# Decoder layer with an RWKV-6 recurrence on eight cores: junk matmuls put between TensorE's steps, and the mixing rows normalised ahead of the core's own rows

## The chip, the cores and the metric

The kernel runs on all 8 cores of one Trainium2 chip. Each core takes one batch entry (256 tokens of 128 channels) and the cores don't talk to each other. The metric is the device time of one execution, in microseconds, of the slowest core. A profile shows each core's span, from its first to its last instruction.

## What is computed

One layer adds three blocks to x: a mixing block with a recurrence, a cross-attention block and a mixture of 16 experts. The change touches only the first block. Cut to what matters there:

```python
x_last = jnp.concatenate([jnp.zeros_like(x[:, :1]), x[:, :-1]], axis=1)
b_a = x_last - x
xx = x + b_a * miu_x
h = jnp.tanh(xx @ A).reshape(5, B * T, 32)
miu = jnp.einsum('smk,skc->smc', h, Bp).reshape(5, B, T, C) + lam
x5 = x[None] + b_a[None] * miu
w_in, k_in, v_in, r_in, g_in = (x5[0], x5[1], x5[2], x5[3], x5[4])
w = td_miu + jnp.tanh(w_in @ tdA) @ tdB
k = k_in @ Wk.T * jnp.exp(jnp.minimum(w, 0.0))
v = v_in @ Wv.T
r = r_in @ Wr.T
g = jnp.tanh(g_in @ Wg1) @ Wg2
y = wkv6(r, k, v, w, u)
```

x here is the layer's input after a layer norm. The reshape of h mixes tokens of all batch entries, so a core needs rows of x that are not its own (the "mixing rows", three tiles) beside its own 256 rows (two tiles). `wkv6` is a recurrence over the 256 tokens for each of two heads.

## The kernel before

Everything is one program per engine, written out by hand in the order in which the engine runs it; semaphores tie the engines together. SyncE issues all loads in one queue (line 296 on: mixing rows `xmix`, `early` with the identity, the shift matrix and A, own rows `xnat`, then the weights). GpSimd loads a small index row `turn` on its own queue (line 315).

The stretch that the change touches runs as follows.

1. TensorE runs ten junk matmuls (`warm(10, 7)`, 512 columns each, bfloat16, line 908), then loads the index row into its registers (line 914), then waits for the normalised mixing rows.
2. VectorE takes statistics of the mixing rows (lines 519, 523, 528), GpSimd raises the variance to the power -0.5 (line 325, buffer `rstd`), and VectorE normalises (`normed`, line 541, buffer `xn`). In VectorE's order the statistics of the own rows, which wait for their load (`dve.wait_ge(d_x, 16)`), stand ahead of the first `normed`.
3. For each of three mixing tiles TensorE transposes (line 921) and multiplies by the shift matrix (line 923). ScalarE copies the transpose (`xmT`, line 385) and VectorE combines both into `xx` (`mix_input`, line 572). `coefficients(q)` (lines 930 and 931) multiplies by A, and ScalarE takes the tanh (`tanh_of`, line 394, buffer `hT`, 15 instructions). Between `coefficients(0)` and `coefficients(1)` TensorE transposes the own rows (line 936), copied to `xT` at line 581.
4. Five projections `miu(W_)`, `miu(R_)`, `miu(K_)`, `miu(G_)`, `miu(V_)` (line 942) multiply a 32-row slice of `hT`, at an offset from the index row, by Bp. Between them stand the two halves of the decay's first product (tdA, lines 949 and 953), its second (tdB, line 958), the receptance (Wr, line 960) and the key (Wk, line 962). VectorE forms `mixed` (line 590) and `x5` (line 596).
5. The recurrence is done in levels 0 to 6 and a last one. `level(j)` (line 978) is two fp32 products with a query side `rp` and a key side `kq`; after each, VectorE scales `rp` (line 631) and GpSimd scales `kq` (line 349) for the next level, and VectorE writes the scores into `at` under a mask (line 642). Other products stand between the levels (lines 988, 991, 993, 998, 1005, 1008).

After the levels come the output of the block, the cross-attention and the experts, which the change leaves as they are.

The junk matmuls read one column of zeros, spread over the operand's shape, and write to a PSUM bank that holds nothing yet. Nobody waits for them, but they stand in TensorE's order:

```python
def warm(n, b, width=512):
    for _ in range(n):
        t.matmul(bank[b][:, 0:width], junk[:].to_broadcast([P, P]), junk[:].to_broadcast([P, width]), start=True, stop=True)
```

Of the kernel before, what the change touches and what calls it, by code (L numbers as in the profile page):

```python
# [90 lines left out]
def decoder_layer(nc, xmix_d, early_d, turn_d, x_d, bp_d, proj_d, ints_d, post_d, ctxT_d, wffn_d, out_d):  # L91
# [4 lines left out]
    with ExitStack() as stack:  # L96
# [147 lines left out]

        MIU = [bank[b][:, 0:S] for b in (0, 1, 7, 5, 0)]
        MIXED = (W_, R_, K_, G_, V_)
        HB = (7, 4, 2)
        Y = (4, 5)  # L250
        OT = ((2, 3), (4, 5))
        FIN = (7, 6)
# [59 lines left out]
        @block.gpsimd  # L312
        def _(pool):
            g = nc.gpsimd
            pool.dma_start(turn[:], turn_d).then_inc(d_turn, 16)
            g.memset(neghalf[:], -0.5).then_inc(init_p, 1)
            g.memset(xT[:, 0:1], 0.0).then_inc(init_p, 1)
            g.memset(rp[:], 0.0).then_inc(init_p, 1)
            g.memset(at[:], 0.0).then_inc(init_p, 1)

            def norm_rstd(n, first, tiles):

                t = slice(first, first + tiles)
                pool.wait_ge(ln_ve, n + 1)
                g.tensor_tensor(rstd[:, t], ve[:, t], neghalf[:, t], ALU.pow).then_inc(ln_rstd, 1)  # L325

            pool.wait_ge(init_p, 4)
            norm_rstd(0, LN_MIX, 1)
            norm_rstd(1, LN_MIX + 1, MT - 1)
            norm_rstd(2, LN_OWN, NK)  # L330


            pool.wait_ge(dec_done, 1)
            pool.wait_ge(k_done, 1)
            for j in range(LEVELS - 1):
                h = 1 << j
                if j > 0:
                    pool.wait_ge(tot_up, j)
                if j < LEVELS - 2:
                    tv = tot[j][:].rearrange("p (n two) -> p n two", two=2)  # L340
                    g.tensor_tensor(tot[j + 1][:], tv[:, :, 0], tv[:, :, 1], ALU.mult).then_inc(tot_up, 1)  # L341
                for k in range(NK if j < LEVELS - 2 else 1):
                    kv = even(kq[:, tile(k)], h)
                    pool.wait_ge(lv[k], j + 1)
                    if j == 0:
                        pool.wait_ge(kq0_done, 1)
                    if j > 0:
                        pool.wait_ge(kq_up[k], j)
                    g.tensor_tensor(kv, kv, bc(total(j, k)[:, :, 1], [P, HD // h, h]), ALU.mult).then_inc(kq_up[k], 1)  # L349

            def low(first, last):

                for e in range(first, last):
                    pool.wait_ge(wh_done, e - WHOLE + 1)
                    g.tensor_tensor(wl[:, e - WHOLE], wffn[:, e, 0:2 * C], wh[:, e - WHOLE].bitcast(F32), ALU.subtract).then_inc(wl_done, 1)  # L355

            low(WHOLE, 5)

            for k in range(NK):
                t = slice(k * NH, (k + 1) * NH)  # L360
                pool.wait_ge(gn_ve, k + 1)
                g.tensor_tensor(grs[:, t], gve[:, t], neghalf[:, t], ALU.pow).then_inc(gn_rstd, 1)
            low(5, 8)
            norm_rstd(3, LN_X, NK)
            low(8, EX - 2)
            for h in range(NK):
                norm_rstd(4 + h, LN_F + h, 1)
            low(EX - 2, EX)

            for i in range(NSIDE):  # L370
                pool.wait_ge(ys_act, NK * (i + 1))
                if i > 1:
                    pool.wait_ge(side_done, i - 1)
                if i > 0:
                    a = ys[:, 0] if i == 1 else side[:]
                    g.tensor_tensor(side[:], a, ys[:, i], ALU.add).then_inc(side_done, 1)

        @block.scalar
        def _(act):
            a = nc.scalar  # L380
            act.preload_act_table(ACT.Exp)
            for k in range(MT):
                act.wait_ge(mix_pe, k + 1)
# [131 lines left out]
        def _(dve):  # L515
            v = nc.vector

            def row_stats(i, src):
                v.bn_stats(stats[:, i, :], src).then_inc(ln_st, 1)
# [34 lines left out]
            for t in range(1, MT):  # L554
                mean_variance(LN_MIX + t)
            with_eps(LN_MIX + 1, MT - 1)
            dve.wait_ge(d_x, 16)
            for t in range(NK):
                row_stats(LN_OWN + t, own(t))
            normed(0, LN_MIX, 1, mix)  # L560
            for t in range(NK):
                mean_variance(LN_OWN + t)
            with_eps(LN_OWN, NK)
            normed(1, LN_MIX + 1, MT - 1, lambda t: mix(1 + t))

            def mix_input(k):

                slots = SLOTS[k]
                dve.wait_ge(mixT_done, k + 1)
                n = len(slots)  # L570
                per_slot = lambda ap: ap.rearrange("p (s q) -> p s q", s=n)
                v.scalar_tensor_tensor(per_slot(xx[:, slots[0] * SRC:(slots[-1] + 1) * SRC]), per_slot(bank[3 + k][:, 0:n * SRC]),
                                       col["miu_x"], per_slot(xmT[:, k, 0:n * ROWS])[:, :, 1:], ALU.mult, ALU.add).then_inc(xx_done, 1)

            mix_input(0)
            normed(2, LN_OWN, NK, own)
            mix_input(1)
            mix_input(2)

            dve.wait_ge(own_pe, 1)  # L580
# [321 lines left out]
        def _(pe):  # L902
            t = nc.tensor

            def warm(n, b, width=512):

                for _ in range(n):
                    t.matmul(bank[b][:, 0:width], junk[:].to_broadcast([P, P]), junk[:].to_broadcast([P, width]), start=True, stop=True)  # L908

            pe.wait_ge(junk_done, 1)  # L910
            warm(10, 7)

            pe.wait_ge(d_turn, 16)
            turn0 = pe.value_load(turn[0:1, 0:1], min_val=0, max_val=NS - 1)
            turns = [(turn0 + s * (B * S % NS)) % NS for s in ORDER]
            pe.wait_ge(d_early, 16)


            for k, slots in enumerate(SLOTS):
                pe.wait_ge(ln_xn, k + 1)  # L920
                t.transpose(bank[k][:, 0:P], xn[:, LN_MIX + k, :], ident)
                c = slice(slots[0] * SRC, (slots[-1] + 1) * SRC)
                t.matmul(bank[3 + k][:, 0:len(slots) * SRC], xn[:, LN_MIX + k, :], shift[:, c], start=True, stop=True).then_inc(mix_pe, 1)

            def coefficients(q):
                s0, s1 = PROJECTED[q]
# [3 lines left out]
                t.matmul(b[:, 0:n], A[:, 0:P], xx[:, s0 * SRC:s1 * SRC], start=True, stop=True)  # L930
                t.matmul(b[0:LR, S:S + n], A[:, P:GR], xx[:, s0 * SRC:s1 * SRC], start=True, stop=True).then_inc(h_pe, 1)  # L931

            coefficients(0)
            pe.wait_ge(ln_xn, LN_X)
            for k in range(NK):
# [5 lines left out]
            def miu(p):  # L941
                t.matmul(MIU[p], bp[:, p, :], hT[:, p, bass.ds(turns[p], S)], start=True, stop=True).then_inc(miu_pe, 1)  # L942

            pe.wait_ge(d_bp, 16)
            pe.wait_ge(h_done, 1)
            miu(W_)
            pe.wait_ge(own_done, 1)
            pe.wait_ge(d_proj, 16)
            t.matmul(bank[3][0:TDR, 0:S], W["tdA"], xT[:, 1:], start=True, stop=False)
            pe.wait_ge(h_done, 2)  # L950
            miu(R_)
            pe.wait_ge(mixed_done, W_ + 1)
            t.matmul(bank[3][0:TDR, 0:S], W["tdA"], mixed[:, W_], start=False, stop=True).then_inc(w1_pe, 1)
            miu(K_)
            pe.wait_ge(h_done, 3)
            miu(G_)
            pe.wait_ge(w1_done, 1)
            t.matmul(bank[3][:, S:2 * S], W["tdB"][0:TDR], w1[:], start=True, stop=True).then_inc(w2_pe, 1)  # L958
            pe.wait_ge(x5_dve, 1)
            t.matmul(bank[4][:, 0:S], W["WrT"], x5[:, R_], start=True, stop=True).then_inc(r_pe, 1)  # L960
            pe.wait_ge(x5_dve, 2)
            t.matmul(bank[6][:, 0:S], W["WkT"], x5[:, K_], start=True, stop=True).then_inc(k_pe, 1)
            miu(V_)
# [16 lines left out]
            def keys(part):  # L980
# [2 lines left out]
                c = slice(part * S, (part + 1) * S)  # L983
                return t.matmul(bank[6][:, c], mqT[:], ctxT[:, c], start=True, stop=True)

            level(0)
            pe.wait_ge(wq_step, 3)
            t.matmul(bank[6][:, 0:C], W["wk"], wqc[:], start=True, stop=True).then_inc(mq_pe, 1)
            level(1)
            pe.wait_ge(x5_dve, 3)  # L990
            t.matmul(bank[7][:, 0:S], W["Wg1"][:, 0:P], x5[:, G_], start=True, stop=True)
            level(2)
            t.matmul(bank[7][0:LR, S:2 * S], W["Wg1"][:, P:GR], x5[:, G_], start=True, stop=True).then_inc(g1_pe, 1)
            level(3)

            pe.wait_ge(ruk_done, 1)
            for k in range(NK):
                last = t.matmul(bank[4][:, k * NH:(k + 1) * NH], ruk[:, tile(k)], W["hsel"], start=True, stop=True)
            last.then_inc(ds_pe, 1)
            level(4)  # L1000

            pe.wait_ge(wv_step, 3)
            pe.wait_ge(mixed_done, NS)
            for k in range(NK):
                t.matmul(bank[5][:, tile(k)], xT[:, 1 + k * P:1 + (k + 1) * P], WvTc[:], start=k == 0, stop=False)
            level(5)
            for k in range(NK):
                last = t.matmul(bank[5][:, tile(k)], mixed[:, V_, tile(k)], WvTc[:], start=False, stop=k == NK - 1)
            last.then_inc(v_pe, 1)
            level(6)  # L1010
            pe.wait_ge(g1_done, 1)
            t.matmul(bank[7][:, 0:S], W["Wg2a"], g1a[:], start=True, stop=False)
# [230 lines left out]
```

## Time and profile before

| | us |
|---|---|
| device time, median of 3 runs | 76.32 (76.18 to 76.38) |
| span of the profiled execution, core 7, the slowest of 8 | 74.4 |
| spans of the other cores | 69.4 (core 6), 72.7 (core 0), the rest 73.5 to 74.2 |
| TensorE busy in core 7 | 66.8 (90%) |
| VectorE, ScalarE, GpSimd busy | 47.5, 35.3, 27.6 |

The profile gives the span of the profiled execution and no device time of its own; the median of the runs stands 1.9 us above the span (76.32 - 74.4), and that is taken as what lies around it. "PEclk" is the TensorE clock that the chip granted, as a share of its full 2.4 GHz; 0.50 is 1.2 GHz. A matmul's end is modelled, so a row that says that TensorE is busy doesn't say that it is busy at full speed. An fp32 matmul stands in the trace as two instructions (x2).

### The profile page before, as it was taken

The numbers are of one execution on the slowest core, as the hardware profiler recorded it, in microseconds if no ns is written. First come the engines' busy times: TensorE is split into PE (matmuls) and PEld (weight loads), VectorE is DVE, ScalarE is ACT, GpSimd is POOL, SyncE is SP. The second block draws the span as 40 slices with busy tenths as digits, with TensorE's granted clock in tenths as the row PEclk, the third lists the DMA queues.
The fourth block names the chain that finished last, engine by engine and source line by source line (L and its number), as shares of the span: only waits on it lengthen the run. The fifth ranks groups of instructions, "written<-read, shape, count | busy, mean of one in ns | idle before, by whom it ended". The sixth has DMA issues, their size and how long they took to land.

```text
span 74.4 us, 1293 instructions; the slowest of 8 cores (69.4 to 74.4 us)
## 1 busy us (share of the span) xinstructions
PE 66.8 (90%) x384; PEld 50.6 (68%) x384; DVE 47.5 (64%) x178; ACT 35.3 (47%) x105; POOL 27.6 (37%) x56
## 2 busy tenths in 40 slices
PE   4951999999999999999999689869999999999960
PEld 2311866326556967959765289449999999999940
DVE  0056850243615996882997974845999999576970
ACT  6000368806242677165346778012964294856300
POOL 4650300000004765872699985581000003347000
PEclk9999555555555559999999999999999999999999
DMA  0997999999920000000000000000000000000002
GB/s 4 213 175 261 279 316 286 335 347 327 352 117 0 0 0 4 0 9 9 0 0 0 0 0 0 0 0 9 0 0 0 0 0 4 9 0 0 0 0 71
DMA packets 2231, 5.81 MB, mean 78 GB/s; under 512 B 272, under 2 KB 912, under 8 KB 2224
## 3 DMA queue, kind: packets, MB, share of 16 engines
q1 hardware_dynamic: 2192, 5.73, 25.5%
q8 instruction: 3, 0.05, 0.3%
q14 instruction: 4, 0.03, 0.2%
q0 software_dynamic: 32, 0.00, 0.0%
HBM read 5.60 MB, written 0.13 MB: 77 GB/s over the span
## 4 chain that ended last, share of the span: by engine, by line
PE 77%; DVE 9%; DMA 6%; POOL 2%; issue 1%; SPq 1%; DVEq 0%
PE ps L1144 11%; PE ps L978 8%; PE ps L942 7%; DMA xnat<-in_x 6%; PE ps L1134 5%; PE ps L1133 5%; PE ps L1132 5%; PE ps L1102 3%; PE ps L1084 3%; PE ps L930 2%; DVE nmax L693 2%; DVE xn L541 2%; PE ps L931 2%; PE ps L960 2%; PE ps L958 2%; POOL rstd L325 2%
## 5 line engine op out<-in xcount | busy, mean ns | idle before, releaser
L355 POOL TENSOR_TENSOR wl<-wffn,wh 128x256 fp32r<-128x256 f32 x15 | 10.5, 728 | 1.2 <-ACT wh L428 1.2
L1144 PE MATMUL ps<-wffn,aa 128*128 128x128 f32 x72 | 10.5, 276 | 0.0
L1132 PE MATMUL ps<-xfh,wh 128*128 128x256 f32 x30 | 9.6, 319 | 0.0
L1144 PEld LDWEIGHTS ps<-wffn,aa 128*128 128x128 f32 x72 | 9.3, 192 | 0.2 <-DVE aa L855 0.2
L504 ACT ACTIVATE sg<-ps 128x256 f32<-128x256 f32 x16 | 5.9, 384 | 7.1 <-PE ps L1134 7.0
L1134 PE MATMUL ps<-xfh,wl 128*128 128x256 f32 x30 | 8.5, 285 | 0.0
L1133 PE MATMUL ps<-xfl,wh 128*128 128x256 f32 x30 | 8.5, 282 | 0.0
L855 DVE TENSOR_TENSOR aa<-sg,ps 128x256 f32<-128x256 f32 (+1 forms) x17 | 6.7, 399 | 1.4 <-PE ps L1144 0.7
L341 POOL TENSOR_TENSOR tot<-tot 128x128 f32<-128x128 f32 (+5 forms) x6 | 1.8, 296 | 14.5 <-DVE kq L606 14.5
L908 PE MATMUL ps<-junk 128*128 128x512 bf16 x19 | 6.2, 478 | 0.9 <-DVE junk L544 0.9
L871 DVE SCALAR_TENSOR_TENSOR xtok<-ps,r_tw,xtok 128x128 f32<-128x128 f32 x20 | 6.0, 344 | 0.8 <-PE ps L1144 0.8
L978 PE MATMUL ps<-rp,kq 128*128 128x128 f32 (+1 forms) x28 | 6.4, 365 | 0.1
L978 PEld LDWEIGHTS ps<-rp,kq 128*128 128x128 f32 (+1 forms) x28 | 5.1, 238 | 1.9 <-DVE kq L606 0.7
L349 POOL TENSOR_TENSOR kq<-kq,tot 128x64 f32<-128x64 f32 x13 | 4.8, 378 | 3.4 <-PE ps L978 3.1
L590 DVE SCALAR_TENSOR_TENSOR mixed<-ps,early,dx 128x256 f32<-128x256 f32 x5 | 2.4, 481 | 5.3 <-PE ps L942 5.3
L1132 PEld LDWEIGHTS ps<-xfh,wh 128*128 128x128 f32 x30 | 5.8, 192 | 0.0
L942 PE MATMUL ps<-hT,bp 32*128 x10 | 5.7, 694 | 0.0
L1133 PEld LDWEIGHTS ps<-xfl,wh 128*128 128x128 f32 x30 | 5.7, 190 | 0.0
L1134 PEld LDWEIGHTS ps<-xfh,wl 128*128 128x128 f32 x30 | 5.6, 188 | 0.0
L325 POOL TENSOR_TENSOR rstd<-ve,neghalf 128x1 f32<-128x1 f32 (+1 forms) x6 | 3.8, 631 | 4.4 <-DVE ve L528 3.3
L631 DVE TENSOR_TENSOR rp<-rp,tot 128x128 f32<-128x128 f32 x13 | 4.0, 319 | 2.0 <-PE ps L978 1.5
L428 ACT ACTIVATE wh<-wffn 128x256 fp32r<-128x256 f32 x15 | 5.1, 407 | 0.0
(191 smaller groups left out, 134.1 us busy)
## 6 DMA issues: line engine op xcount, KB each, us to landing
wffn<-in_wffn SPq DMA_DIRECT2D x6, 576.0 KB, 11.7
proj<-in_proj SPq DMA_DIRECT2D x1, 497.0 KB, 6.6
post<-in_post SPq DMA_DIRECT2D x1, 416.0 KB, 7.5
early<-in_early SPq DMA_DIRECT2D x1, 279.0 KB, 4.6
ctxT<-in_ctxT SPq DMA_DIRECT2D x1, 256.0 KB, 7.9
xmix<-in_x_mix SPq DMA_DIRECT2D x1, 192.0 KB, 2.8
ints<-in_ints SPq DMA_DIRECT2D x1, 162.0 KB, 6.8
xnat<-in_x SPq DMA_DIRECT2D x1, 128.0 KB, 4.6
```

Of the source, the lines that this page charges most:

```text
L325: g.tensor_tensor(rstd[:, t], ve[:, t], neghalf[:, t], ALU.pow).then_inc(ln_rstd, 1)
L355: g.tensor_tensor(wl[:, e - WHOLE], wffn[:, e, 0:2 * C], wh[:, e - WHOLE].bitcast(F32), ALU.subtract).then_inc(wl_done, 1)
L504: a.activation(sg[:, e % DEPTH, :], gate, ACT.Silu).then_inc(sg_done, 1)
L855: v.tensor_tensor(aa[:, e % DEPTH, t], sg[:, e % DEPTH, t], up[:, t], ALU.mult).then_inc(aa_done, 1)
L871: add(h, v.scalar_tensor_tensor(xtok[:, h, :], y_at(r, h), R["tw"][:, h, r:r + 1], xtok[:, h, :], ALU.mult, ALU.add))
L908: t.matmul(bank[b][:, 0:width], junk[:].to_broadcast([P, P]), junk[:].to_broadcast([P, width]), start=True, stop=True)
L942: t.matmul(MIU[p], bp[:, p, :], hT[:, p, bass.ds(turns[p], S)], start=True, stop=True).then_inc(miu_pe, 1)
L978: t.matmul(scores(j)[0:m, k * NH:(k + 1) * NH, :], kq[:, k * P:k * P + m], odd(both, h), start=True, stop=True).then_inc(lv[k], 1)
L1132: t.matmul(dst, hi, xfh[:], start=True, stop=False)
L1133: t.matmul(dst, hi, xfl[:], start=False, stop=False)
L1134: last = t.matmul(dst, lo, xfh[:], start=False, stop=True)
L1144: last = t.matmul(y_at(e, h), aa[:, e % DEPTH, tile(h)], wffn[:, e, 2 * C:3 * C], start=e <= E, stop=e != E)
```

## The change

On TensorE, `keep(n)` issues n junk matmuls of 256 columns to bank 7, and `keep_on(n)` the same to bank 6 after waiting for `mq_done`. There are 43 in all: 8 after the ten of the start, 2 ahead of `coefficients(0)`, 3 ahead of `miu(W_)`, 18 from there to level 0, 2 between level 0 and level 1, and 2 ahead of each of levels 2 to 6. The load of the index row into TensorE's registers moves from ahead of the first transpose to behind `coefficients(2)`. On VectorE the three `normed` of the mixing rows and `mix_input(0)` go ahead of the wait for the own rows. The load of the index row from memory moves from GpSimd's queue to ScalarE's. Bank numbers change so that bank 7 is free for the junk: the shift product shares a bank with its transpose.

```diff
-        MIU = [bank[b][:, 0:S] for b in (0, 1, 7, 5, 0)]
+        MIU = [bank[b][:, 0:S] for b in (0, 1, 2, 5, 0)]
...
-        HB = (7, 4, 2)
+        HB = (3, 4, 5)
...
-            pool.dma_start(turn[:], turn_d).then_inc(d_turn, 16)
...
+            act.dma_start(turn[:], turn_d).then_inc(d_turn, 16)
             act.preload_act_table(ACT.Exp)
...
-            dve.wait_ge(d_x, 16)
-            for t in range(NK):
-                row_stats(LN_OWN + t, own(t))
-            normed(0, LN_MIX, 1, mix)
-            for t in range(NK):
-                mean_variance(LN_OWN + t)
-            with_eps(LN_OWN, NK)
-            normed(1, LN_MIX + 1, MT - 1, lambda t: mix(1 + t))
...
+            normed(0, LN_MIX, 1, mix)
+            normed(1, LN_MIX + 1, MT - 1, lambda t: mix(1 + t))
             mix_input(0)
+            dve.wait_ge(d_x, 16)
+            moments(LN_OWN, NK, own)
+            mix_input(1)
             normed(2, LN_OWN, NK, own)
-            mix_input(1)
             mix_input(2)
...
+            def keep(n):
+
+                warm(n, 7, S)
+
+            def keep_on(n):
+
+                pe.wait_ge(mq_done, 1)
+                warm(n, 6, S)
...
             warm(10, 7)
-
-            pe.wait_ge(d_turn, 16)
-            turn0 = pe.value_load(turn[0:1, 0:1], min_val=0, max_val=NS - 1)
-            turns = [(turn0 + s * (B * S % NS)) % NS for s in ORDER]
+            keep(8)
             pe.wait_ge(d_early, 16)
...
+            keep(2)
             coefficients(0)
...
+            pe.wait_ge(d_turn, 16)
+            turn0 = pe.value_load(turn[0:1, 0:1], min_val=0, max_val=NS - 1)
+            turns = [(turn0 + s * (B * S % NS)) % NS for s in ORDER]
+            keep(3)
             pe.wait_ge(d_bp, 16)
             pe.wait_ge(h_done, 1)
             miu(W_)
             pe.wait_ge(own_done, 1)
             pe.wait_ge(d_proj, 16)
             t.matmul(bank[3][0:TDR, 0:S], W["tdA"], xT[:, 1:], start=True, stop=False)
+            keep(3)
             pe.wait_ge(h_done, 2)
             miu(R_)
+            keep(3)
...
+            keep(2)
             level(0)
...
+            keep_on(2)
             level(6)
```

VectorE's order at the start, as a difference (BN_STATS, BN_AGGR and `ve` are the statistics, `xn` the normalised rows, `xnat` the own rows, `xx` the mixed input):

```order
+L541 TENSOR_SCALAR xn<-xmix,mv,rstd 128x128 [waits ln_rstd] x2
+L541 TENSOR_SCALAR xn<-xmix,mv,rstd 128x128
+L563 SCALAR_TENSOR_TENSOR xx<-ps,early,xmT 128x104 [waits mixT_done]
 L519 BN_STATS stats<-xnat 128x6 [waits d_x]
 L519 BN_STATS stats<-xnat 128x6
-L541 TENSOR_SCALAR xn<-xmix,mv,rstd 128x128 [waits ln_rstd]
 L523 BN_AGGR mv<-stats 128x2 [waits ln_st] x2
 L528 TENSOR_SCALAR ve<-mv 128x2 [waits ln_mv]
-L541 TENSOR_SCALAR xn<-xmix,mv,rstd 128x128 [waits ln_rstd]
-L541 TENSOR_SCALAR xn<-xmix,mv,rstd 128x128
-L572 SCALAR_TENSOR_TENSOR xx<-ps,early,xmT 128x104 [waits mixT_done]
+L563 SCALAR_TENSOR_TENSOR xx<-ps,early,xmT 128x104 [waits mixT_done]
```

The own rows' statistics now stand behind three normalisations and the first `xx`, which itself waits for TensorE and ScalarE.

TensorE's order from `coefficients(0)` to `miu(R_)`, before:

```order
L930 MATMUL ps<-xx,early 128x52 [waits xx_done]
L931 MATMUL ps<-xx,early 32x52
L936 MATMUL ps<-early,xn 128x128 [waits ln_xn]
L936 MATMUL ps<-early,xn 128x128
...
L942 ISA [waits h_done,d_bp]
L942 MATMUL ps<-hT,bp 128x256
L949 MATMUL ps<-xT,proj 64x256 [waits d_proj,own_done]
L942 ISA [waits h_done]
L942 MATMUL ps<-hT,bp 128x256
```

and in the changed kernel:

```order
L903 MATMUL ps<-junk 128x256 x2
L931 MATMUL ps<-xx,early 128x52 [waits xx_done]
L932 MATMUL ps<-xx,early 32x52
L938 MATMUL ps<-early,xn 128x128 [waits ln_xn]
L938 MATMUL ps<-early,xn 128x128
...
L947 TENSOR_LOAD turn [waits d_turn]
L947 ISA x2
L903 MATMUL ps<-junk 128x256 x3
L944 ISA [waits h_done,d_bp]
L944 MATMUL ps<-hT,bp 128x256
L955 MATMUL ps<-xT,proj 64x256 [waits d_proj,own_done]
L903 MATMUL ps<-junk 128x256 x3
```

Two junk matmuls come ahead of `coefficients(0)` and none between it and the own rows' transposes; the register load and three more come ahead of `miu(W_)`.

## Rows read from the trace of the kernel before

**Rows 1.** The page: TensorE's granted clock in 40 slices of 1.86 us.

```profile
PEclk9999555555555559999999999999999999999999
```

**Rows 2.** Windows of core 7: length, busy us by engine, PEclk, DMA share, GB/s.

```profile
6.00:8.00 2.00, 0.83 (x5) 0.70 (x6) 1.58 (x9) 0.26 (x1) 0.56 (x1) 0.88 0.85 261
...
28.00:32.00 4.00, 3.93 (x30) 3.44 (x28) 3.07 (x10) 2.05 (x7) 2.56 (x9) 1.00 0.01 2
```

**Rows 3.** Windows of core 6, the fastest.

```profile
8.00:12.00 4.00, 3.64 (x18) 1.86 (x17) 1.65 (x5) 3.87 (x14) 0.00 (x0) 1.00 1.03 294
12.00:16.00 4.00, 4.00 (x11) 2.27 (x10) 2.41 (x7) 2.30 (x9) 0.00 (x0) 0.65 1.00 318
```

**Rows 4.** Timeline of TensorE, core 7: start, us, line, what, idle before it.

```profile
0.94 3.88 PE L908 MATMUL ps<-junk 128*128 128x512 bf16 x10 [0.94 <-DVE junk L544]
7.15 0.30 PE L921 MATMUL ps<-early,xn 128*128 128x128 f32 x1 [2.33 <-DVE xn L541]
...
9.71 0.69 PE L936 MATMUL ps<-early,xn 128*128 128x128 f32 x2
...
12.38 1.22 PE L942 MATMUL ps<-hT,bp 32*128 x2
...
23.07 1.22 PE L978 MATMUL ps<-rp,kq 128*128 128x128 f32 x4
...
31.57 0.66 PE L978 MATMUL ps<-rp,kq 128*64 128x128 f32 x4
```

**Rows 5.** The same of core 6.

```profile
5.77 0.45 PE L921 MATMUL ps<-early,xn 128*128 128x128 f32 x1 [0.39 <-DVE xn L541]
...
7.63 0.28 PE L931 MATMUL ps<-xx,early 128*32 128x52 f32 x2
7.84 0.44 PE L936 MATMUL ps<-early,xn 128*128 128x128 f32 x2
...
9.52 0.69 PE L942 MATMUL ps<-hT,bp 32*128 x2
...
11.11 0.69 PE L942 MATMUL ps<-hT,bp 32*128 x2 [0.32 <-ACT hT L394]
...
13.44 1.22 PE L958 MATMUL ps<-w,proj 64*128 64x256 f32 x2
```

**Rows 6.** Timeline of VectorE and of GpSimd, core 7.

```profile
6.27 0.49 DVE L519 BATCH_NORM_STATS2 stats<-xnat 128x6 f32<-128x128 f32 x2 [1.56 <-DMA xnat<-in_x]
...
7.98 0.33 DVE L572 SCALAR_TENSOR_TENSOR xx<-ps,early,xmT 128x104 f32<-128x104 f32 x1
8.22 0.59 DVE L541 TENSOR_SCALAR xn<-xnat,mv,rstd 128x128 f32<-128x128 f32 x2
...
4.50 1.24 POOL L325 TENSOR_TENSOR rstd<-ve,neghalf 128x1 f32<-128x1 f32 x2 [1.45 <-DVE ve L528]
7.44 0.72 POOL L325 TENSOR_TENSOR rstd<-ve,neghalf 128x2 f32<-128x2 f32 x1 [1.70 <-DVE ve L528]
```

**Rows 7.** The register load of the index row on TensorE's queue, core 7.

```profile
L914 PEldq TENSOR_LOAD <-turn x1: 488/488/488, 6.0 to 6.0; - x1
```

**Rows 8.** Timeline of TensorE: ten junk matmuls in core 1, four later in core 7.

```profile
0.93 4.45 PE L908 MATMUL ps<-junk 128*128 128x512 bf16 x10 [0.93 <-DVE junk L544]
...
41.17 1.03 PE L908 MATMUL ps<-junk 128*128 128x512 bf16 x4
```

**Rows 9.** Windows of core 0, in which the clock came back earlier.

```profile
24.00:28.00 4.00, 3.93 (x23) 3.22 (x22) 3.96 (x12) 3.86 (x15) 2.86 (x10) 0.83 0.01 2
```

**Rows 10.** Timeline of TensorE, core 0: first projection, levels 0 and 6.

```profile
11.47 1.22 PE L942 MATMUL ps<-hT,bp 32*128 x2
...
22.16 1.22 PE L978 MATMUL ps<-rp,kq 128*128 128x128 f32 x4
...
29.88 0.32 PE L978 MATMUL ps<-rp,kq 128*64 128x128 f32 x1
```

More of the change, by code:

```diff
@@ L571, in mix_input @@
                 per_slot = lambda ap: ap.rearrange("p (s q) -> p s q", s=n)
-                v.scalar_tensor_tensor(per_slot(xx[:, slots[0] * SRC:(slots[-1] + 1) * SRC]), per_slot(bank[3 + k][:, 0:n * SRC]),
+                v.scalar_tensor_tensor(per_slot(xx[:, slots[0] * SRC:(slots[-1] + 1) * SRC]), per_slot(bank[k][:, P:P + n * SRC]),
                                        col["miu_x"], per_slot(xmT[:, k, 0:n * ROWS])[:, :, 1:], ALU.mult, ALU.add).then_inc(xx_done, 1)
+            normed(0, LN_MIX, 1, mix)
+            normed(1, LN_MIX + 1, MT - 1, lambda t: mix(1 + t))
             mix_input(0)
+            dve.wait_ge(d_x, 16)
+            moments(LN_OWN, NK, own)
+            mix_input(1)
             normed(2, LN_OWN, NK, own)
-            mix_input(1)
             mix_input(2)
@@ L903, in _, with warm @@
             t = nc.tensor
-            def warm(n, b, width=512):
+            def warm(n, b, width=512, at=0):
                 for _ in range(n):
-                    t.matmul(bank[b][:, 0:width], junk[:].to_broadcast([P, P]), junk[:].to_broadcast([P, width]), start=True, stop=True)
+                    t.matmul(bank[b][:, at:at + width], junk[:].to_broadcast([P, P]), junk[:].to_broadcast([P, width]), start=True, stop=True)
+            def keep(n):
[3 more added lines that the diff above has]
+                warm(n, 6, S)
             pe.wait_ge(junk_done, 1)
             warm(10, 7)
-            pe.wait_ge(d_turn, 16)
-            turn0 = pe.value_load(turn[0:1, 0:1], min_val=0, max_val=NS - 1)
-            turns = [(turn0 + s * (B * S % NS)) % NS for s in ORDER]
+            keep(8)
             pe.wait_ge(d_early, 16)
@@ L922, in _ @@
                 c = slice(slots[0] * SRC, (slots[-1] + 1) * SRC)
-                t.matmul(bank[3 + k][:, 0:len(slots) * SRC], xn[:, LN_MIX + k, :], shift[:, c], start=True, stop=True).then_inc(mix_pe, 1)
+                t.matmul(bank[k][:, P:P + len(slots) * SRC], xn[:, LN_MIX + k, :], shift[:, c], start=True, stop=True).then_inc(mix_pe, 1)
             def coefficients(q):
@@ L954, in _ @@
             miu(K_)
+            keep(3)
             pe.wait_ge(h_done, 3)
             miu(G_)
+            keep(3)
             pe.wait_ge(w1_done, 1)
             t.matmul(bank[3][:, S:2 * S], W["tdB"][0:TDR], w1[:], start=True, stop=True).then_inc(w2_pe, 1)
+            keep(2)
             pe.wait_ge(x5_dve, 1)
             t.matmul(bank[4][:, 0:S], W["WrT"], x5[:, R_], start=True, stop=True).then_inc(r_pe, 1)
+            keep(2)
             pe.wait_ge(x5_dve, 2)
@@ L984, in keys @@
                 return t.matmul(bank[6][:, c], mqT[:], ctxT[:, c], start=True, stop=True)
+            keep(2)
             level(0)
@@ L988, in _ @@
             t.matmul(bank[6][:, 0:C], W["wk"], wqc[:], start=True, stop=True).then_inc(mq_pe, 1)
+            keep(2)
             level(1)
@@ L991, in _ @@
             t.matmul(bank[7][:, 0:S], W["Wg1"][:, 0:P], x5[:, G_], start=True, stop=True)
+            keep_on(2)
             level(2)
             t.matmul(bank[7][0:LR, S:2 * S], W["Wg1"][:, P:GR], x5[:, G_], start=True, stop=True).then_inc(g1_pe, 1)
+            keep_on(2)
             level(3)
@@ L999, in _ @@
             last.then_inc(ds_pe, 1)
+            keep_on(2)
             level(4)
@@ L1005, in _ @@
                 t.matmul(bank[5][:, tile(k)], xT[:, 1 + k * P:1 + (k + 1) * P], WvTc[:], start=k == 0, stop=False)
+            keep_on(2)
             level(5)
@@ L1009, in _ @@
             last.then_inc(v_pe, 1)
+            keep_on(2)
             level(6)
```

## The prediction, on record before the changed kernel ran

> **What bounds the kernel now.** I read four views. First the page: the clock granted to TensorE is 1.2 GHz from the fifth to the fifteenth slice and 2.4 GHz afterwards [rows 1]. Then the windows of core 7, the slowest core: 0.88 over 6 to 8 us and 1.00 from 28 us on [rows 2]. At two levels, 0.88 over 2 us means that the clock fell at 7.5 us. Then the timeline of TensorE in core 7. It runs ten junk matmuls until 4.8 us, idles for 2.33 us until the first transpose at 7.15, and from then on shows no idle: first projection 12.38, level 0 at 23.07, level 6 at 31.57 [rows 4]. What follows level 6 takes 42.8 us (74.4 - 31.57; core 0: 72.7 - 29.88 = 42.8 [rows 10]), so only the time at which level 6 starts counts.
>
> Last, core 6. It ends 5 us before core 7. It started its first transpose at 5.77 and kept 2.4 GHz until 13.2 us (1.00 over 8 to 12, 0.65 over 12 to 16, that is 1.2 us at full clock) [rows 3]. From own-row transposes to first projection it needs 1.68 us (7.84 to 9.52 [rows 5]) where core 7 needs 2.67 (9.71 to 12.38 [rows 4]). So up to level 0 the kernel is bound by TensorE at half clock, and full clock there is worth several us. The catch, for this change, is in what came before each fall. In core 7 the clock fell after the idle stretch and a short run of transposes. In core 6 it fell at 13.2 us although TensorE had been idle for 0.32 us only [rows 5]; what it had been doing was the projections with 32 active rows and the decay products with 64 columns.
>
> **The start (step A).** The first normalisation no longer waits for the own rows' statistics (6.27 us [rows 6]). GpSimd delivers both `rstd` between 5.1 and 5.74 (4.50 + 1.24 [rows 6]), so the first transpose can start at about 5.9, when core 6 started its own (5.77 [rows 5]); that is 1.2 us before 7.15. The eight junk matmuls lie in a wait only where the clock is up: ten of 512 columns take 4.45 us at half clock and four take 1.03 at full clock [rows 8], so one of 256 columns takes 0.22 and 0.13, both with a share of the last one's modelled end in them; I use 0.21 and 0.11, which is one column per cycle at 1.2 and 2.4 GHz. In core 7 the eight end at 4.8 + 0.9 = 5.7; in core 1, whose ten end near 5.4, at up to 7.1.
>
> **The own rows (step B).** Their statistics now wait for the first `xx`, which follows the first transpose, the shift product and ScalarE's copy. In core 7 `xx` starts 0.83 us after the first transpose (7.98 - 7.15) and takes 0.33 [rows 4, 6]: done at 5.9 + 1.16 = 7.1. From the own statistics to the own normalisation the trace has 8.22 - 6.27 = 1.95 us, with GpSimd's 0.72 in it and one mixing tile's normalisation that is no longer between them, so 1.7; the normalisation of both tiles takes 0.59 [rows 6]. The own rows' transposes start at 7.1 + 1.7 + 0.6 = 9.4, I say 9.3, against 9.71. Of the 1.2 us gained, 0.4 are left. Meanwhile TensorE finishes `coefficients(0)` at about 8.0 (in core 6, 7.63 + 0.28 is 2.1 us after 5.77 [rows 5]) and idles for 1.3 us, with no junk matmul there.
>
> **The register load (step C).** It was hidden under the wait for the mixing rows. Behind `coefficients(2)` it costs 0.49 us [rows 7], or nothing if the queue runs it beside the last products. With three junk matmuls (0.33 to 0.63) the first projection starts between 9.3 + 1.68 + 0.33 = 11.3 and 9.3 + 2.67 + 0.49 + 0.63 = 13.1. I take 12.6, since I expect the clock to fall in this piece; against 12.38 that is +0.2.
>
> **Does the clock hold?** This decides the sign. Before, the own transposes followed the first transpose by 2.07 us in core 6 at full clock; the same work now spreads over 3.4 us with a hole of 1.3 and perhaps a second one at the register load. That lies between the case that held (core 6, 5.8 to 9.5 us without a hole) and the case that fell (core 7, hole of 2.33 us), and all eight cores have to hold it, since the slowest one counts. I expect it to fall in most cores between 9 and 12 us. The Trainium skill (TensorE: Matmul & The Clock Gate, "Why this matters for your kernels") asks only that long idle gaps between bursts be avoided; no gap left here is long by its measure, so by it the clock would hold and the first rival below would come. Core 6's fall with 0.32 us of idle speaks against reading it that way.
>
> **The junk between projections and levels (steps D and E).** At half clock TensorE is the path: from the first projection to level 0 both core 7 (12.38 to 23.07) and core 0 (11.47 to 22.16) take 10.69 us [rows 4, 10], though their rows arrived at different times, so I see no wait in there to put junk into. 18 junk matmuls cost 18 x 0.21 = 3.8 us. They would cost 2.0 (18 x 0.11) if the clock were up, and nothing if the steps were waits. Behind level 0 come 12 more: 2.5 us at half clock, 1.3 at full clock. The clock came back 4.9 us behind level 0 in core 7 (23.07 to 28.0 [rows 2, 4]) and 3.2 in core 0 (22.16 to 25.4, from 0.83 over 24 to 28 [rows 9, 10]), so about half of the 12 run at either clock: 1.9 us, of which 0.4 fall beside VectorE, which is busy for 3.96 of 4 us there [rows 9] and sets the pace of the later levels. That makes 1.5.
>
> The rest costs nothing. The index row's load on ScalarE's queue ends well before its first use at about 10 us. ScalarE's table load is pushed back, but it has nothing else to do before 6 us. The shift product in its transpose's bank is read by the same readers as before. `keep_on` waits for a copy that follows a product issued two steps before.
>
> **Sum.** +0.2 (A to C) + 3.8 (D) + 1.5 (E) = 5.5 us on core 7. Cores that run the eight junk matmuls at half clock start up to 1.2 us later than core 7; the slowest core is likely one of them, and I add 0.3. Span 74.4 + 5.8 = 80.2, and with the 1.9 around it **82.1 us**. The ends: with the first projection at 11.3 (-1.1) and the rest as it is, 3.8 + 1.5 - 1.1 = +4.2 or 80.5; with the first projection at 13.1 (+0.7), all 12 at half clock (2.5) and a start 1.2 us late, 3.8 + 0.7 + 2.5 + 1.2 = +8.2 or 84.5.
>
> The Trainium skill (same page, "What happens when you issue a matmul") says that TensorE can load weights while an earlier matmul runs. By it each junk matmul would hide part of the next step's weight load, and the sum would be nearer its lower end; no row here has a junk matmul ahead of an fp32 product without a wait between.
>
> **Rivals.**
> - *The clock holds in all cores up to level 0* (faster). The place is TensorE between 8 and 12 us, and it decides whether the granted clock of the slowest core is still 1.00 at 12 us. For it: core 6 held it over transposes and coefficients; against it: the new hole. Price: first projection at 11.3; from there to tdB 3.92 as in core 6 (9.52 to 13.44 [rows 5]) plus 12 junk matmuls at 0.11 = 1.3, so 16.5; tdB, Wr, Wk and the last projection at 0.65 each (core 6's first projection has 0.69 with its modelled end) plus 6 x 0.11 = 3.3, level 0 at 19.8; levels 0 to 6 as in core 0 (7.7 us [rows 10]) plus 0.2 net, level 6 at 27.7. That is 3.9 us before core 7's 31.57 [rows 4]: 76.3 - 3.9 = 72.4 us.
> - *The clock falls, but the junk brings it back before the recurrence* (slower, by less). Then the junk from Wr on costs half, and Wr, Wk, the last projection and levels 0 to 3 run at full clock: -0.6 for six junk matmuls, -1.6 for three products (1.22 against 0.69 each [rows 4, 5]) and -0.8 for the levels (8.5 us in core 7, 7.7 in core 0 [rows 4, 10]), so 82.1 - 3.0 = 79.1 us. For it: two or three junk matmuls stand in every step; against it: the junk is a smaller part of a step at half clock than the step itself.
> - *The matmuls' busy time is partly waits* (no change). If the modelled ends cover waits, the junk is free and only the start counts: 76.1 to 76.5. Against it: the equal 10.69 us in two cores, and the step from own rows to first projection, which shrinks from 2.67 to 1.68 us in core 6.
>
> **How the numbers follow.** Forecast 0.64, second rival 0.18, first rival 0.14, third 0.04. A measurement tells 0.3% (0.2 us) from no change. Slower 0.64 + 0.18 = 0.82, faster 0.14, same 0.04. The range 78.0 to 84.5 holds the second rival and the forecast with its ends, and leaves out the other two, some 0.2 with the tails.
>
> **What would show it.** In the changed profile: the first transposes near 5.9 us (core 1's like near 7); own transposes at 9.3 behind an idle of 1.3 us (step B); a granted clock of 0.50 in most cores from some point between 9 and 12 us until beyond level 0; steps of 1.15 us for a projection plus 0.21 per junk matmul; level 0 of the slowest core at 26 to 28 us in place of 23. A clock of 1.00 through 12 us in all cores and level 0 near 20 would prove me wrong.

## The result and the profile after

The changed kernel takes 77.84 us (median of 4 runs, 77.80 to 77.91) against 76.35 before: a ratio of 1.019, with a 95% interval of 1.014 to 1.025. The interval lies above 1, so the change is slower, by 1.5 us and not by the 5.8 that I forecast, and 77.84 lies just under the range's lower end of 78.0. In some executions of any of these kernels a whole die runs longer at a lower clock, and the ratios leave such executions out.

The spans fall into two groups. This is the view of all cores (span, mean granted clock):

```profile
core 0: 70.6 us, clock 1.000
core 1: 70.1 us, clock 1.000
core 2: 76.0 us, clock 0.910
core 3: 76.0 us, clock 0.908
core 4: 75.8 us, clock 0.910
core 5: 70.6 us, clock 1.000
core 6: 75.6 us, clock 0.909
core 7: 70.2 us, clock 1.000
```

Four cores kept 2.4 GHz and end 4 us before the old slowest core; four lost it and end 1.2 to 1.6 us behind it. Which cores lose it changes from run to run, but in each of the four runs at least three did, on both dies, and the slowest core sets the time. A mean of 1.000 alone doesn't show that a core ran at full clock: core 1 of the kernel before has 1.000 too, and its first projection takes 1.22 us, as at half clock. What shows it in the four cores here is the length of their steps (0.69 us for the same projection, below). The windows of core 2 (length, busy us by engine, the granted clock, DMA share, GB/s) show when the clock fell and came back:

```profile
8.00:12.00 4.00, 2.78 (x15) 1.69 (x15) 1.63 (x5) 2.82 (x11) 0.53 (x1) 0.91 0.98 277
12.00:16.00 4.00, 4.00 (x12) 1.35 (x11) 1.10 (x3) 1.56 (x5) 0.00 (x0) 0.50 0.97 317
...
24.00:28.00 4.00, 4.00 (x22) 2.44 (x21) 2.81 (x8) 2.16 (x8) 2.36 (x7) 0.88 0.00 0
```

With 1.00 before and 0.50 after it, 0.91 over 8 to 12 us puts the fall at 11.3 us; 0.88 over 24 to 28 puts the return at 25.0. The timeline of TensorE in the same core (start, us, line, what, idle before it):

```profile
0.93 4.97 PE L903 MATMUL ps<-junk 128*128 128x512 bf16 x18 [0.93 <-DVE junk L544]
5.78 0.30 PE L922 MATMUL ps<-early,xn 128*128 128x128 f32 x1
...
7.47 0.28 PE L932 MATMUL ps<-xx,early 128*32 128x52 f32 x2
9.22 0.44 PE L938 MATMUL ps<-early,xn 128*128 128x128 f32 x2 [1.47 <-DVE xn L541]
...
10.78 0.51 PE L903 MATMUL ps<-junk 128*128 128x256 bf16 x3
11.22 1.15 PE L944 MATMUL ps<-hT,bp 32*128 x2
12.30 1.11 PE L955 MATMUL ps<-xT,proj 128*64 128x256 f32 x2
13.35 0.82 PE L903 MATMUL ps<-junk 128*128 128x256 bf16 x3
14.10 1.22 PE L944 MATMUL ps<-hT,bp 32*128 x2
...
21.99 0.60 PE L903 MATMUL ps<-junk 128*128 128x256 bf16 x2
22.39 1.06 PE L971 MATMUL ps<-x,proj 128*128 128x256 f32 x2
...
24.66 0.83 PE L944 MATMUL ps<-hT,bp 32*128 x2
25.42 0.39 PE L903 MATMUL ps<-junk 128*128 128x256 bf16 x2
25.66 0.62 PE L990 MATMUL ps<-rp,kq 128*128 128x128 f32 x4
...
33.17 0.65 PE L990 MATMUL ps<-rp,kq 128*64 128x128 f32 x4
```

The lines answer to [rows 4]; the first stands for the 18 junk matmuls of the start. The first transpose starts at 5.8 instead of 7.15, the own rows' transposes at 9.22 instead of 9.71, behind an idle of 1.47 us. From 11.3 us on a step has its old length and three junk matmuls take 0.75 us between the starts of their neighbours (13.35 to 14.10). Against core 7 of before, level 6 starts 1.60 us later (33.17 against 31.57), and that is made of three pieces: first projection 1.16 earlier (11.22 against 12.38), the way to level 0 3.75 longer (14.44 against 10.69), levels 0 to 6 0.99 shorter (7.51 against 8.50). The spans differ by the same 1.6.

A core that kept the clock (7) looks like this:

```profile
0.93 5.45 PE L903 MATMUL ps<-junk 128*128 128x512 bf16 x18 [0.93 <-DVE junk L544]
...
9.63 0.44 PE L938 MATMUL ps<-early,xn 128*128 128x128 f32 x2 [1.59 <-DVE xn L541]
...
11.63 0.69 PE L944 MATMUL ps<-hT,bp 32*128 x2
...
19.93 0.62 PE L990 MATMUL ps<-rp,kq 128*128 128x128 f32 x4
...
27.35 0.65 PE L990 MATMUL ps<-rp,kq 128*64 128x128 f32 x4
```

It had the same hole, 0.1 us longer, and started 0.4 us later. The first projection to level 0 takes 8.3 us in it and 14.4 in core 2, with the same instructions. The length of the hole doesn't sort the cores: core 4 lost the clock with 1.60 us. The length of the start does. The 18 junk matmuls take 4.63 to 4.97 us in the four cores that lost the clock and 5.36 to 5.89 in the four that kept it. The instructions are the same, so the shorter block is the one in which the clock rose earlier.

### The profile page after: what moved, and what is told of

It reads as the page before. It is cut to its first block, busy times and chain, and to the rows that moved or that the text cites. A ratio compares the mean times of both kernels' runs of the same rounds, so it can differ in the third digit from the quotient of the medians.

```text
span 76.0 us, 1379 instructions; the slowest of 8 cores (70.1 to 76.0 us)
## 1 busy us (share of the span) xinstructions
PE 68.9 (91%) x427; PEld 50.5 (66%) x427; DVE 47.4 (62%) x178; ACT 35.3 (46%) x105; POOL 26.7 (35%) x55
## 4 chain that ended last, share of the span: by engine, by line
PE 76%; DVE 11%; DMA 4%; POOL 3%; issue 2%; ACT 0%; DVEq 0%; POOLq 0%
PE ps L1163 11%; PE ps L903 9%; PE ps L944 7%; PE ps L990 5%; PE ps L1153 5%; PE ps L1152 5%; PE ps L1151 5%; DMA xmix<-in_x_mix 4%; POOL rstd L324 3%; PE ps L1121 3%; DVE xn L541 3%; PE ps L1103 3%; DVE nmax L688 2%; PE ps L968 2%; PE ps L996 1%
## 5 line engine op out<-in xcount | busy, mean ns | idle before, releaser
L903 PE MATMUL ps<-junk 128*128 128x256 bf16 (+1 forms) x62 | 15.4, 378 | 0.9 <-DVE junk L544 0.9
L903 PEld LDWEIGHTS ps<-junk 128*128 128x128 bf16 x62 | 6.2, 115 | 9.1 <-issue 6.6
L354 POOL TENSOR_TENSOR wl<-wffn,wh 128x256 fp32r<-128x256 f32 x15 | 10.5, 729 | 1.2 <-ACT wh L428 1.2
L1163 PE MATMUL ps<-wffn,aa 128*128 128x128 f32 x72 | 10.5, 276 | 0.0
L394 ACT ACTIVATE hT<-ps 32x104 f32<-32x104 f32 (+1 forms) x15 | 4.6, 318 | 1.6 <-PE ps L932 1.5
L990 PE MATMUL ps<-rp,kq 128*128 128x128 f32 (+1 forms) x28 | 4.8, 292 | 0.1
```

The source lines that it names most:

```text
L903: t.matmul(bank[b][:, at:at + width], junk[:].to_broadcast([P, P]), junk[:].to_broadcast([P, width]), start=True, stop=True)
L990: t.matmul(scores(j)[0:m, k * NH:(k + 1) * NH, :], kq[:, k * P:k * P + m], odd(both, h), start=True, stop=True).then_inc(lv[k], 1)
L1163: last = t.matmul(y_at(e, h), aa[:, e % DEPTH, tile(h)], wffn[:, e, 2 * C:3 * C], start=e <= E, stop=e != E)
```

## Experiments

The theory: a core loses the clock because of the hole of 1.5 us between `coefficients(0)` and the own rows' transposes, and at half clock the junk then costs more than the start gained. Rivals: the junk's own time on TensorE; the late own rows; something behind the hole. Each time stands beside a median of the kernel before on the same chip, 76.1 to 76.3 us.

**Fill the hole with junk.**

```diff
             coefficients(0)
+            keep(12)
             pe.wait_ge(ln_xn, LN_X)
```

> The changed kernel with 12 more junk matmuls of 256 columns between coefficients(0) and the wait for the own rows. Theory (the clock falls because TensorE idles 1.5 us there): granted clock 1.00 in all eight cores, all spans 70.1 to 70.7 as in the four cores that held it, 72.0 to 72.5 us. Rival (it is the junk's own time on TensorE that made the change slower): 12 more can only add, 77.8 to 79. Rival (the clock falls for what is run behind the own rows, not for the hole): spans stay at 75.6 to 76.0 in some cores, 77.8.

Measured: 72.28 us against 76.06, ratio 0.947 (0.935 to 0.960). No core lost the clock in any of four runs: the 32 spans lie between 69.2 and 70.8 us. The timeline of core 1, and then of core 7 with its window:

```profile
8.13 1.52 PE L903 MATMUL ps<-junk 128*128 128x256 bf16 x12
9.79 0.44 PE L939 MATMUL ps<-early,xn 128*128 128x128 f32 x2
...
11.79 0.69 PE L945 MATMUL ps<-hT,bp 32*128 x2
```

```profile
0.93 4.52 PE L903 MATMUL ps<-junk 128*128 128x512 bf16 x18 [0.93 <-DVE junk L544]
...
7.07 1.52 PE L903 MATMUL ps<-junk 128*128 128x256 bf16 x12
...
8.00:12.00 4.00, 3.88 (x24) 2.11 (x22) 2.12 (x6) 2.75 (x9) 0.01 (x1) 1.00 1.01 301
```

Twelve more instructions on the busiest engine take 5.6 us off the time of the change. Since some cores keep the clock with the hole open, the profile has to be read by the length of the start block. In the three profiled runs with the hole open and junk around it (the change, and the two experiments below that take junk out of it from the receptance on), the 11 cores whose block took 5.16 us or less all lost the clock between 10.5 and 11.7 us, and the 13 with 5.33 or more kept it. Seven of the eight cores here have 5.36 or more and are of the kind that kept it anyway; core 7, with 4.52, is the one that tells. Below, where nothing stands behind the filled hole or where it is filled with work, nine more cores with 4.74 to 5.02 us still had full clock at 12 us. So in a core in which the clock rose early the open hole was the cause of the fall, and both rivals fall with it. The hole alone is not enough; why the early rise matters is open.

**The new order alone**, all 43 junk matmuls removed (each `keep(n)` and `keep_on(n)` call deleted).

> The changed kernel without any of the 43 junk matmuls: only the new order of the start is left. Theory: first transposes near 5.9, first projection near 11.9, then 10.69 us to level 0 and 8.5 to level 6 as before, level 6 near 31.1, so 75.6 to 76.1 us, a little under before. Rival (late own rows are what costs): slower than before, over 76.6.

Measured: 76.03 us against 76.06. In core 5 the first transpose starts at 5.83 and the first projection at 11.97:

```profile
5.83 0.42 PE L921 MATMUL ps<-early,xn 128*128 128x128 f32 x1 [0.45 <-DVE xn L541]
...
9.38 0.62 PE L936 MATMUL ps<-early,xn 128*128 128x128 f32 x2 [1.59 <-DVE xn L541]
...
11.97 1.22 PE L942 MATMUL ps<-hT,bp 32*128 x2
```

Of 1.3 us gained at the first transpose, 0.4 reach the first projection (12.38 in [rows 4]) and none can be told in the time. In this profile all eight cores lost the clock. The reorder moves the wait from ahead of the transposes to behind them.

**The junk alone**, VectorE's order of before (the own rows' statistics ahead of the first normalisation again).

```diff
+            dve.wait_ge(d_x, 16)
+            for t in range(NK):
+                row_stats(LN_OWN + t, own(t))
             normed(0, LN_MIX, 1, mix)
+            for t in range(NK):
+                mean_variance(LN_OWN + t)
+            with_eps(LN_OWN, NK)
             normed(1, LN_MIX + 1, MT - 1, lambda t: mix(1 + t))
             mix_input(0)
-            dve.wait_ge(d_x, 16)
-            moments(LN_OWN, NK, own)
-            mix_input(1)
             normed(2, LN_OWN, NK, own)
+            mix_input(1)
             mix_input(2)
```

> The changed kernel with VectorE's order of before: own statistics ahead of the mixing rows' normalisation again, all 43 junk matmuls kept. Theory: the hole before the own rows is gone and a shorter one ahead of the first transpose takes its place (1.2 us or less behind the eight junk matmuls); cores that hold the clock end near 70.5 to 71, and if none falls the time is 72.5 to 73; if some fall, 77 to 79. Rival (junk's own time): 77.8 or over, with the granted clock of no bearing.

Measured: 71.50 us against 76.06, ratio 0.936 (0.924 to 0.947), below the 72.5 to 73 that I expected; no core lost the clock. So the junk is worth 4.6 us with VectorE's old order, and the new order turned that gain into a loss. Core 2 of this run:

```profile
7.54 0.30 PE L926 MATMUL ps<-early,xn 128*128 128x128 f32 x1 [1.95 <-DVE xn L541]
...
9.17 0.28 PE L936 MATMUL ps<-xx,early 128*32 128x52 f32 x2
9.38 0.44 PE L942 MATMUL ps<-early,xn 128*128 128x128 f32 x2
...
11.38 0.69 PE L948 MATMUL ps<-hT,bp 32*128 x2
```

Here TensorE idles longer, 1.95 us where I had expected 1.2 or less, but in one piece behind 18 junk matmuls that took 4.66 us, and from 7.54 on it has no gap. It kept the clock where 1.47 us between short pieces of work lost it.

**No junk in the levels**, in the changed kernel: the 12 junk matmuls behind level 0 removed.

> The changed kernel without the 12 junk matmuls between level 0 and level 6. Theory: they stood beside VectorE's pace and ran at full clock, so they cost 0.3 to 0.7 us; slowest core still one whose clock fell near 11 us; 77.1 to 77.5 us. Rival (junk's own time is the path): 12 x 0.11 = 1.3 us less, 76.5 us.

Measured: 77.84 to 80.08 us, median 79.88 of 5: not faster, as both theories had it, but slower in four of five runs. In the profiled run core 1 lost the clock as before. Its levels 0 and 6:

```profile
25.78 0.62 PE L990 MATMUL ps<-rp,kq 128*128 128x128 f32 x4
...
33.08 0.65 PE L990 MATMUL ps<-rp,kq 128*64 128x128 f32 x4
```

It needs 7.30 us between them and 7.51 with the junk, so at full clock the 12 cost 0.2 us, a little under the 0.3 to 0.7 that I had expected. In each of the four other runs one core has a span of 77.8 to 78.3 with a mean clock of 0.87 to 0.89, where 0.91 was the lowest of the changed kernel. At two levels that is 17.0 to 20.5 us at half clock in place of 13.7. None of these cores was profiled, so where the extra time at half clock lies is not shown. The removed junk stands behind level 0, which in core 2 of the change comes after the return at 25.0; a second fall within the levels fits as well as a later return. The next run shows a later return at another place.

**No junk ahead of the receptance, the key and level 0**, in the changed kernel (three `keep(2)` removed).

> The changed kernel without the six junk matmuls ahead of the receptance, the key and level 0. Theory (the junk there, with the dense products it stands between, is what brought the clock back at 24.3 to 25 us, ahead of level 0): in the cores whose clock fell it comes back one step later in some, behind level 0, so that what is saved (6 x 0.21 = 1.3 us) is partly lost again; slowest core 75.5 to 77.5, 77 to 79.5 us. Rival (the return has nothing to do with them): it stays at the same time and the slowest core ends 1 us earlier, 76.8 us.

Measured: 79.76 us (79.53 to 80.09), slower than the change by 1.9 us with six instructions fewer, and just above the range that I had given. Windows and timeline of core 5, span 77.7:

```profile
24.00:28.00 4.00, 4.00 (x16) 3.16 (x16) 2.84 (x8) 1.62 (x7) 1.94 (x5) 0.50 0.02 4
28.00:32.00 4.00, 4.00 (x19) 2.52 (x19) 2.43 (x8) 2.29 (x9) 1.95 (x7) 0.61 0.01 2
```

```profile
25.21 1.22 PE L988 MATMUL ps<-rp,kq 128*128 128x128 f32 x4
...
34.93 0.65 PE L988 MATMUL ps<-rp,kq 128*64 128x128 f32 x4
```

The clock returned at 31.1 us (0.61 over 28 to 32) and not at 25.0. Level 0 starts 0.45 us earlier than in core 2 of the change (25.21 against 25.66), levels 0 to 6 take 9.7 us and not 7.5. Over all four runs the eight cores that lost the clock have means of 0.868 to 0.888, or 17.1 to 20.5 us at half clock; the 17 of the changed kernel all have 0.908 to 0.910, or 13.6 to 14.0. After a fall near 11 us, the junk around the dense products is what brought the clock back ahead of level 0.

**Hole filled, junk from the first projection on removed** (33 junk matmuls fewer than in the first experiment).

> The changed kernel with the hole filled (12 junk matmuls) and without the 33 junk matmuls from ahead of the first projection to level 6. Theory (what TensorE does between projections decides as much as the hole): the clock holds beyond 9 us and then falls between 12 and 15 us, as it did in core 6 of before behind the same projections, and comes back only in the levels; slowest core 73.5 to 75.5, 75 to 77 us. Rival (the hole is all that matters): 1.00 throughout and no junk on the path, spans near 67.5 to 68, about 69.5 us.

Measured: 72.25 us (72.05 to 72.42), the same as with the 33. The clock fell about where I had expected it (14.5 to 16.1 us, in seven of eight cores), but it came back sooner, and the 75 to 77 us that I had worked out from that did not come. Core 5, the slowest:

```profile
12.00:16.00 4.00, 3.86 (x12) 1.84 (x12) 2.79 (x8) 3.02 (x12) 0.00 (x0) 0.82 0.97 316
...
24.00:28.00 4.00, 3.93 (x27) 3.48 (x26) 2.68 (x9) 1.80 (x7) 2.44 (x8) 0.90 0.02 6
```

It lost the clock at 14.6 us, behind the fourth projection, and had it back at 24.8; the six others had it back at 21.4 to 22.9 us. What the fall costs, the missing junk gives back. So in this kernel the hole decides 5.6 us. Once it is filled, the 33 junk matmuls behind it make no difference that can be told, against none.

**One junk matmul per place**, from the first projection to level 0, in VectorE's order of before (`keep(3)` and `keep(2)` to `keep(1)` at eight places).

> VectorE's order of before with the junk, but one junk matmul in place of three or two at each of the eight places from the first projection to level 0 (13 fewer). Theory: where the clock holds, each junk matmul taken away gives back its 0.11 us, 1.4 us in all, 70.1 us; if one is too few in some cores, those fall behind the first projection and the slowest core ends over 74. Rival (the junk at full clock lies in waits and is free): 71.5 us again.

Measured: 70.66 to 73.21 us, median 72.12 of 6. In the fastest run all cores but one held the clock and the slowest span was 68.9; in the other five some cores fell to a mean clock of 0.95 to 0.98 and ended 1 to 3 us later. So one is too few to hold the clock in every core. Where nearly nothing falls the gain is 0.8 us, from a single run, of the 1.4 that the theory gave; and a core that falls loses 1 to 3 us and doesn't end over 74.

**No junk in the levels**, in VectorE's order of before.

> VectorE's order of before with the junk, without the 12 junk matmuls between level 0 and level 6. Theory: with the clock up VectorE sets the pace of the levels and the clock holds there by itself, as it does in the kernel before from 28 us on; level 0 to level 6 goes from 7.4 to about 7.2 us, 71.2 to 71.4 us. Rival (junk is on the path there too): 1.3 us less, 70.2 us.

Measured: 71.38 us (70.85 to 71.95), against 71.50 with it (71.21 to 71.88, on another chip); ratio to before 0.934 (0.930 to 0.939). Where the clock holds, the 12 are worth 0.1 us, which can't be told from nothing.

**Fill the hole with work.** `coefficients(1)` and `(2)` don't need the own rows, so they go ahead of them; the junk in the levels is left out.

```diff
             coefficients(0)
+            coefficients(1)
+            coefficients(2)
+            pe.wait_ge(d_turn, 16)
+            turn0 = pe.value_load(turn[0:1, 0:1], min_val=0, max_val=NS - 1)
+            turns = [(turn0 + s * (B * S % NS)) % NS for s in ORDER]
             pe.wait_ge(ln_xn, LN_X)
...
             mix_input(1)
-            normed(2, LN_OWN, NK, own)
             mix_input(2)
+            normed(2, LN_OWN, NK, own)
```

> The changed kernel with the hole filled by work: coefficients(1) and (2) go ahead of the own rows' transposes on TensorE, mix_input(2) ahead of the own rows' normalisation on VectorE, the register load in between, and no junk matmuls between level 0 and level 6. Theory (work keeps the clock as junk does, and ScalarE's tanh is no longer cut in two): own transposes at 9.2 as before, first projection at 10.0 in place of 11.2, granted clock 1.00 in all cores, spans 68.9 to 69.4, 70.7 to 71.2 us. Rival (the stretch between own rows and first projection is what holds the clock later on): some cores fall near 13 us and end over 75.

Measured: 71.27 us against 76.31, ratio 0.935 (0.931 to 0.939). The clock held in all cores of the profiled run, five of which have a start block of 4.74 to 5.02 us. Of the six runs one took 74.67 us, with all four cores of one die at 0.90 to 0.92. In core 4 the wait for the own rows is gone; what is left is 0.41 us for `xx`:

```profile
8.75 0.47 PE L931 MATMUL ps<-xx,early 128*128 128x104 f32 x2 [0.41 <-DVE xx L563]
...
10.14 0.44 PE L943 MATMUL ps<-early,xn 128*128 128x128 f32 x2
...
10.84 0.69 PE L947 MATMUL ps<-hT,bp 32*128 x2
```

The first projection starts at 10.84 and not at 10.0 as I had worked out, since the own rows' transposes stand behind all coefficients, and the whole chain began 0.75 us later in this core than in core 2 of the change (first transpose at 6.53 against 5.78); the time is just above the range expected.

**Two junk matmuls where there were three**, in that kernel.

> The run before with two junk matmuls at each of the five places that had three. Theory: 4 or 5 x 0.11 us less where the clock holds, 70.2 to 70.8 us, and no core falls. Rival (two are too few): some cores fall between 13 and 16 us and end 1 to 3 us later, 72 us or more.

Measured: 70.66 us against 76.31, ratio 0.927 (0.923 to 0.931): the fastest version, 5.6 us under before. It stands nearer the edge, too: in one of its six runs core 2 had a mean clock of 0.886 and a span of 74.6, and that run took 76.43 us. The three other cores of its die kept 1.00, so this looks like the clock lost as above, for 17 us; it wasn't profiled and is left open.

## Why the prediction was wrong

**Bound and decision point: right.** The kernel is bound by TensorE's half clock up to the levels, the hole lies where I put it, and the slowest core is one that loses the clock between 9 and 12 us (10.6 to 11.3 in the four cores). The experiment that fills the hole shows the cause. I had expected it to fall in most cores; it fell in 17 of 32 over the four runs. And the cores that I took for the slowest, those in which the clock rises late, so that the eight junk matmuls start them late, are the ones that kept the clock.

**Steps A and B: right.** First transpose 5.8 (5.9 forecast), own rows 9.22 (9.3), idle 1.47 (1.3).

**Step C: mis-sized, 12.6 forecast, 11.22 measured.** I had taken the fall of the clock into this piece and counted most of the register load. Both were wrong. The clock held until 11.3 us, so the stretch ran at full speed. And the load hid. In core 2 the view of its instruction has it at 9.4 us, beside the coefficient products that run from 9.49 to 10.8:

```profile
L947 PEldq TENSOR_LOAD <-turn x1: 488/488/488, 9.4 to 9.4; - x1
L947 PEldq FUSED_REGOPS  x1: 172/172/172, 10.0 to 10.0; - x1
```

I had named this case as the lower bound ("or nothing if the queue runs it beside the last products") and should have taken it. That is 1.4 us.

**Step D: right in kind, and in its sum partly by luck.** 10.69 + 3.8 = 14.5 us forecast from first projection to level 0, 14.44 measured in core 2. The 18 junk matmuls took 4.07 us between the starts of their neighbours and not 3.8: four groups of three at 0.75, two pairs at 0.40 and 0.43, and a last pair at 0.24, with the clock back. The steps between them took 10.37 us and not 10.69, mainly because the last projection had the returned clock (0.76 us against 1.15). The two differences cancel. At half clock a junk matmul costs 0.20 to 0.25 us, where 0.21 was taken.

**Step E: wrong in kind, 2.5 us.** I took levels 0 to 6 at 8.5 + 1.5 = 10.0 us; they took 7.51. The sum let the clock return 3 to 5 us behind level 0, as it did in the trace of before. But the junk changes that too: it came back at 25.0, 0.7 us ahead of level 0. About half of the 2.5 us is the levels' own work at full clock (7.30 us without junk, where 8.5 was taken), and half is the 12 junk matmuls, which cost 0.2 us there and not 1.5. Without six of the junk matmuls it returned at 31.1 and the levels took 9.7 us, which is near the case that the sum had priced. The second rival had this kind of mechanism (chance 0.18, 79.1 us). From a first projection at 11.2 it would have come to 77.7, close to the measured time, but by luck: it took 2.2 us off for the junk and the three products from Wr on, of which some 0.6 came, and 0.8 off the levels, where 2.5 came. With the two steps, and the 0.3 added for late cores, which did not show, 1.4 + 2.5 + 0.3 = 4.2 us are accounted for: 82.1 - 4.2 = 77.9.

**The first rival** (full clock up to level 0 in all cores, 72.4 us) was priced well: the cores that held it have spans of 70.1 to 70.6 where its time less the 1.9 around the span gives 70.5, and with the hole filled the kernel took 72.28. It failed at the place that it named, TensorE between 8 and 12 us.

**The page.** By the reading of the Trainium skill's rule on idle gaps (TensorE: Matmul & The Clock Gate, "Why this matters for your kernels") no gap was long enough to matter. The trace disagrees: the clock was lost in core 2 with no idle stretch over 1.47 us between the start and the fall, and kept with 1.95 us in the run with junk alone. The measurement decides.

## What to carry to other kernels

When junk matmuls are to keep TensorE's clock up, look for the waits that are left between the first short pieces of work. Here one gap left open took the clock away, and then every junk matmul behind it cost double and lay on the path. Look for work that can be moved into the gap first: here the two coefficient steps and the register load kept the clock as twelve junk matmuls did. When an edit changes how busy the engine is, take neither the fall nor the return of the clock from the old trace, and judge a kernel on several cores by the worst core of several runs, since the same program keeps the clock in one core and loses it in the next.

## What the hardware showed that I had not expected

The length of an idle stretch alone doesn't tell whether the clock falls: 1.95 us between 18 junk matmuls and a gapless stretch kept it, 1.47 us between short pieces lost it, and 1.59 us in another core of the same run kept it. What sorted the cores of one program was how long its first 18 junk matmuls took, up to 5.16 us or from 5.33 on. Nor does a nearly full queue keep the clock: with the hole filled and no junk behind it, core 5 was busy for 3.86 of 4 us from 12 to 16 and lost the clock at 14.6 us, behind products that use 32 rows or 64 columns of the array. And removing instructions made the kernel slower: six junk matmuls fewer cost 1.9 us.
